# Six first rows in place of four, and a reordered closing, in a two-layer graph network kernel

## The edit

The first rows become six; two of them are summed in the two banks of `again`, which are free until then. The first three chunks are native in place of two. The first block of x and the first chunk are each loaded in one transfer, x by ScalarE's queue. In the closing the statistics of the first 14 rows are taken in pairs; `complete`, `add_x`, `measure`, `root`, `invert`, the normalisation and the stores move to other places in the lists. All else in the diff passes the sizes and the indices of the pairs through.

```diff
-FIRST = 4
+FIRST = 6
+BANKS = 4
+NATIVE = 3
+PAIRED = 14
+LATER = 6
+BACKLOG = 9
...
+        self.groups = [[r, r + 1] for r in range(0, PAIRED, 2)] + [[r] for r in range(PAIRED, blocks)]
+        self.group_of = {r: g for g, rows in enumerate(self.groups) for r in rows}
...
+        def bank_of(r):
+
+            if r < FIRST:
+                return one[:, r, :] if r < BANKS else again[:, r - BANKS, :]
+            return one[:, (r - FIRST) % BANKS, :]
...
# sync: first transfers and stores
-            sp.dma_start(side[:, 0, :HALF * P], x_n[0, :, :HALF * P]).then_inc(x_half_in, 16)
-            sp.dma_start(a_raw[:, 0, 0, :], a_t[0, :, 0, :]).then_inc(a_half_in, 16)
-            sp.dma_start(a_raw[:, 0, 1, :], a_t[0, :, 1, :]).then_inc(a_in[0], 16)
-            sp.dma_start(side[:, 0, HALF * P:], x_n[0, :, HALF * P:]).then_inc(x_in[0], 16)
...
-                if c.kind == CLOSE and n + 1 == row_ends(c.row) and c.row >= 5:
-                    store(c.row - 5)
-                if n > 0 and (c.kind != CLOSE or not c.home):
+                if c.kind == CLOSE and n + 1 == row_ends(c.row) and c.row >= BACKLOG:
+                    store(c.row - BACKLOG)
+                if c.kind != CLOSE or not c.home:
                     load(n)
...
# scalar: first transfer, closing
+            act.dma_start(side[:, 0, :], x_n[0, :, :]).then_inc(x_in[0], 16)
             nc.scalar.preload_act_table(ACT.Sqrt)
...
             for w, i in plan.order:
-                if i == 1 and w >= 3:
-                    normalise(w - 3)
-                if i == 1:
-                    seed_b2(w)
                 if w == 0 and i == 2:
                     round_h(last_row)
-                if i == 3 and w >= 2:
-                    root(w - 2)
+                if i == 2 and w >= LATER:
+                    normalise(w - LATER)
+                if i == 3:
+                    seed_b2(w)
+                if i == 3 and w % 2 == 0 and w >= 4:
+                    root(w // 2 - 2)
                 if plan.at[w, i] in plan.made:
                     round_chunk(plan.at[w, i])
-            normalise(blocks - 3)
-            for w in range(blocks - 2, blocks):
-                root(w)
+            for w in range(blocks - LATER, blocks):
+                g = plan.group_of[w]
+                if w == plan.groups[g][0] and w >= PAIRED - 2:
+                    root(g)
                 normalise(w)
...
# vector: closing
                 if i == 1 and w >= 2:
+                    complete(w - 2)
+                if i == 2 and w >= 3:
+                    measure(w - 3)
+                if i == 2 and w % 2 == 1 and w >= 5:
+                    invert((w - 5) // 2)
+                if i == 2 and w >= 2:
                     add_x(w - 2, range(TILES // 2))
-                if i == 2 and w >= 2:
-                    measure(w - 2)
-                if i == 3 and w >= 1:
-                    complete(w - 1)
-                if i == 3 and w >= 2:
-                    invert(w - 2)
                 if plan.at[w, i] in plan.made:
                     rest_of_chunk(plan.at[w, i])
+            measure(blocks - 3)
+            complete(blocks - 2)
+            invert(plan.group_of[blocks - 3])
             add_x(blocks - 2, range(TILES // 2))
             measure(blocks - 2)
-            invert(blocks - 2)
+            invert(plan.group_of[blocks - 2])
             complete(last_row)
...
# tensor
+                    elif n == plan.first[s] and s[0] == "again":
+                        pe.wait_ge(s_made, FIRST)
```

More of the change, by code:

```diff
@@ L73, in __init__ @@
             for half in range(CHUNKS):
-                self.chunks.append(Chunk(kind, r, kb, half, [("one", r)], None, r == 0 and kb == 0))
+                self.chunks.append(Chunk(kind, r, kb, half, [("one", r)], None, len(self.chunks) < NATIVE))
         for r in range(FIRST, blocks):
@@ L202, in gnn_kernel @@
         b2_sb = sb("b2_sb", [P, D])
-        stats = sb("stats", [P, 2, 3 * TILES])
+        stats = sb("stats", [P, 2, 2 * 3 * TILES])
         eps = sb("eps", [P, 1])
[L205 to L210, removed]
+        guess = sb("guess", [P, 2 * TILES])
+        newton = sb("newton", [P, 2 * TILES])
+        inverse = sb("inverse", [P, 2, 2 * TILES])
+        shift = sb("shift", [P, 2, 2 * TILES])
+        one = psum("one", [P, BANKS, BLOCK])
         two = psum("two", [P, BLOCK])
@@ L216, in gnn_kernel @@
         zeros_set, eps_set = sem("zeros_set"), sem("eps_set")
-        x_half_in, a_half_in = sem("x_half_in"), sem("a_half_in")
         x_in = [sem(f"x_in{g}") for g in rows]
@@ L263, in out_bank, with of_group, inverse_of, shift_of @@
         def out_bank(w, pair):
-            bank = small[:, :] if w == last_row and pair == 1 else one[:, w % FIRST, :]
+            bank = small[:, :] if w == last_row and pair == 1 else one[:, w % BANKS, :]
             return bank[:, pair * 2 * D:(pair + 1) * 2 * D]
+        def bank_of(r):
+            if r < FIRST:
+                return one[:, r, :] if r < BANKS else again[:, r - BANKS, :]
+            return one[:, (r - FIRST) % BANKS, :]
+        def of_group(g):
+            n = len(plan.groups[g]) * TILES
+            return stats[:, g % 2, :3 * n].rearrange("p (t c) -> p t c", c=3), n
+        def inverse_of(w, t):
+            at = w % 2 * TILES + t if w < PAIRED else t
+            return inverse[:, plan.group_of[w] % 2, at:at + 1]
+        def shift_of(w, t):
+            at = w % 2 * TILES + t if w < PAIRED else t
+            return shift[:, plan.group_of[w] % 2, at:at + 1]
         def by_turns(pair_of_tiles):
@@ L335, in _ @@
                     sp.dma_start(b2_sb[:, :], b2).then_inc(w2_in, 16)
-            for w in range(blocks - 5, last_row):
+            for w in range(blocks - BACKLOG, last_row):
                 store(w)
@@ L355, in round_x @@
             def round_x(kb):
-                if kb == 0:
-                    act.wait_ge(x_half_in, 16)
                 act.wait_ge(x_in[kb], 16)
@@ L378, in seed_b2 @@
                     act.wait_ge(w2_in, 32)
-                if w < FIRST:
-                    act.wait_ge(s_made, blocks - FIRST + w + 1)
+                if w < BANKS:
+                    act.wait_ge(s_made, max(r for r in rows[FIRST:] if (r - FIRST) % BANKS == w) + 1)
                 else:
-                    act.wait_ge(residual_made, w - FIRST + 1)
+                    act.wait_ge(residual_made, 2 * (w - BANKS) + 2)
                 for pair in range(2) if w == last_row else [None]:
@@ L387, in seed_b2 @@
                         act.wait_ge(h_lo_made, blocks)
-                    bank = one[:, w % FIRST, :] if pair is None else out_bank(w, pair)
+                    bank = one[:, w % BANKS, :] if pair is None else out_bank(w, pair)
                     tiles = bank.rearrange("p (t d) -> p t d", d=D)
@@ L391, in seed_b2, with root @@
                         .then_inc(b2_seeded, 1)
-            def root(w):
-                if w == 0:
+            def root(g):
+                if g == 0:
                     act.wait_ge(eps_set, 1)
-                act.wait_ge(measured, w + 1)
-                spread = stats[:, w % 2, :].rearrange("p (t c) -> p t c", c=3)[:, :, 2]
-                nc.scalar.activation(guess[:, :], spread, ACT.Sqrt, bias=eps[:, 0:1], scale=1.0 / D)\
+                act.wait_ge(measured, plan.groups[g][-1] + 1)
+                of_tiles, n = of_group(g)
+                nc.scalar.activation(guess[:, :n], of_tiles[:, :, 2], ACT.Sqrt, bias=eps[:, 0:1], scale=1.0 / D)\
                     .then_inc(rooted, 1)
             def normalise(w):
-                act.wait_ge(shift_made, w + 1)
+                act.wait_ge(shift_made, plan.group_of[w] + 1)
                 for t in range(TILES // 2 if w == last_row else TILES):
                     last = nc.scalar.activation(x_again[:, w, t * D:(t + 1) * D], residual_tile(w, t),
-                                                ACT.Identity, scale=inverse[:, w % 2, t:t + 1],
-                                                bias=shift[:, w % 2, t:t + 1])
+                                                ACT.Identity, scale=inverse_of(w, t), bias=shift_of(w, t))
                 last.then_inc(result_made, 1)
+            act.dma_start(side[:, 0, :], x_n[0, :, :]).then_inc(x_in[0], 16)
             nc.scalar.preload_act_table(ACT.Sqrt)
@@ L464, in take_s @@
                     dve.wait_ge(h_summed, r)
-                nc.vector.tensor_copy(s_sb[:, :], one[:, r % FIRST, :]).then_inc(s_made, 1)
+                nc.vector.tensor_copy(s_sb[:, :], bank_of(r)).then_inc(s_made, 1)
             def rest_of_h(r):
@@ L499, in measure @@
             def measure(w):
+                at = w % 2 * 3 * TILES if w < PAIRED else 0
                 for pair in range(TILES // 2):
                     dve.wait_ge(residual_made, 2 * w + pair + 1)
-                    last = nc.vector.bn_stats(stats[:, w % 2, 6 * pair:6 * pair + 6], residual_pair(w, pair))
```

(34 more changed lines are left out.)

## What the kernel has to compute

```python
def _layernorm(x, axis=-1, eps=1e-05):
    m = jnp.mean(x, axis=axis, keepdims=True)
    v = jnp.var(x, axis=axis, keepdims=True)
    return (x - m) / jnp.sqrt(v + eps)

def _L0_gnn_ref(x, A, W1, b1, W2, b2):
    h = jax.nn.relu(jnp.matmul(A, jnp.matmul(x, W1)) + b1)
    h = jax.nn.relu(jnp.matmul(A, jnp.matmul(h, W2)) + b2)
    return h

x = _layernorm(x + _L0_gnn_ref(x, adj, W1, b1, W2, b2), axis=-1)
```

## Baseline

| what | before |
|---|---|
| median of 3 runs | 1459.42 us |
| the profiled execution, and its span | 1459.31 us, 1457.5 us |
| TensorE matmuls, busy | 1437.5 us (99%) |
| VectorE, busy | 1065.5 us (73%) |
| ScalarE, busy | 893.6 us (61%) |
| DMA | 435.50 MB, mean 299 GB/s |

### Profiler output for the unedited kernel

One profiled execution on the slowest core, in us unless ns is written; L12 is line 12 of the kernel. 1 busy time (PEld: TensorE's weight loads), 2 busy tenths in 40 slices (PEclk: granted clock), 3 DMA queues, 4 the chain that ended last, 5 costly groups with the idle time before them and its releaser, 6 DMA issues.

```text
span 1457.5 us, 16793 instructions
## 1 busy us (share of the span) xinstructions
PE 1437.5 (99%) x6390; PEld 1177.5 (81%) x6390; DVE 1065.5 (73%) x1071; ACT 893.6 (61%) x937; POOL 0.2 (0%) x4
## 2 busy tenths in 40 slices
PE   8999999999999999999999999999999999999997
PEld 6788888888888888888888888888888888888665
DVE  6999987777777776766767676666666567667777
ACT  6788876666566655665556565555555546555775
POOL 0000000000000000000000000000000000000000
PEclk9999999999999999999999999999999999999999
DMA  9999999998898888888888888878887879888893
GB/s 367 408 408 408 403 326 328 327 329 320 293 307 298 302 282 281 302 274 292 271 273 285 273 268 276 268 262 277 267 265 262 249 247 321 316 302 326 286 296 110
DMA packets 123776, 435.50 MB, mean 299 GB/s; under 512 B 13744, under 2 KB 14768, under 8 KB 123696
## 3 DMA queue, kind: packets, MB, share of 16 engines
q1 hardware_dynamic: 123552, 434.30, 85.9%
q10 hardware_dynamic: 144, 0.13, 0.0%
HBM read 430.18 MB, written 4.19 MB: 298 GB/s over the span
## 4 chain that ended last, share of the span: by engine, by line
PE 90%; DVE 5%; ACT 3%; DMA 2%; issue 0%; SPq 0%; ACTq 0%
PE one L615 15%; PE one L616 15%; PE one L617 15%; PE again L615 8%; PE again L616 8%; PE again L617 8%; PE two L615 7%; PE two L616 7%; PE two L617 7%; DVE a_lo L447 3%; DMA a_raw<-a_t 2%; ACT x_again L405 1%; ACT a_hi L348 1%; PE small L625 1%; DVE stats L502 1%; DVE side L486 1%
## 5 line engine op out<-in xcount | busy, mean ns | idle before, releaser
L447 DVE TENSOR_TENSOR a_lo<-a_raw,a_hi 128x1024 fp32r<-128x1024 f32 x783 | 950.6, 1224 | 367.7 <-ACT a_hi L348 331.7
L348 ACT CAST a_hi<-a_raw 128x1024 fp32r<-128x1024 f32 x783 | 825.3, 1056 | 512.0 <-PE two L617 357.7
L615 PE MATMUL one<-a_hi,x_lo 128*128 128x512 f32 x1012 | 396.1, 391 | 2.2 <-DVE a_lo L447 1.9
L616 PE MATMUL one<-a_hi,x_hi 128*128 128x512 f32 x1012 | 393.9, 389 | 0.0
L617 PE MATMUL one<-a_lo,x_hi 128*128 128x512 f32 x1012 | 393.9, 389 | 0.0
L615 PEld LDWEIGHTS one<-a_hi,x_lo 128*128 128x128 f32 x1012 | 189.9, 188 | 45.8 <-DVE a_lo L447 4.3
L617 PEld LDWEIGHTS one<-a_lo,x_hi 128*128 128x128 f32 x1012 | 189.9, 188 | 39.7
L616 PEld LDWEIGHTS one<-a_hi,x_hi 128*128 128x128 f32 x1012 | 190.1, 188 | 38.3
L615 PE MATMUL again<-a_hi,h_lo 128*128 128x512 f32 x554 | 219.2, 396 | 0.1
L617 PE MATMUL again<-a_lo,h_hi 128*128 128x512 f32 x554 | 215.8, 390 | 0.0
L616 PE MATMUL again<-a_hi,h_hi 128*128 128x512 f32 x554 | 215.7, 389 | 0.0
(11 more groups left out here) (65 smaller groups left out, 309.3 us busy)
## 6 DMA issues: line engine op xcount, KB each, us to landing
a_raw<-a_t SPq DMA_DIRECT2D x794, 512.0 KB, 5.1
x_again<-x_n SPq DMA_DIRECT2D x16, 256.0 KB, 3.8
side<-x_n SPq DMA_DIRECT2D x15, 256.0 KB, 7.6
out<-x_again SPq DMA_DIRECT2D x15, 256.0 KB, 5.4
h_lo_place<-a_t SPq DMA_DIRECT2D x6, 512.0 KB, 7.1
x_hi_place<-a_t SPq DMA_DIRECT2D x3, 512.0 KB, 6.2
a_raw<-a_t SPq DMA_DIRECT2D x2, 256.0 KB, 3.6
side<-x_n SPq DMA_DIRECT2D x2, 128.0 KB, 3.3
```

The source lines that it names most:

```text
L348: nc.scalar.copy(hi(n), raw(n)).then_inc(a_hi_made, 1)
L447: nc.vector.tensor_tensor(lo(n), raw(n), hi(n), ALU.subtract).then_inc(a_lo_made, 1)
L615: nc.tensor.matmul(total(s), lo_of[:, c.kb, k], hi(n)[:, t, :], start=begins, stop=False)
L616: nc.tensor.matmul(total(s), hi_of[:, c.kb, k], hi(n)[:, t, :], start=False, stop=False)
```

## Forecast, written ahead of the run

The matrix engine was taken as the limit nearly everywhere, with only the start and the closing to win: 1459.4 - 9.8 (closing) - 2.0 (start and six rows) + 0.5 (end) = 1448.1 us; predicted 1448 us, range 1443 to 1454.

## Measured

New time over old: 0.9891, so faster.

The changed kernel takes 1443.38 us (median of 4 runs, 1443.24 to 1443.45) against 1459.42 us before (1458.53 to 1459.48): ratio 0.9891, 95% interval 0.9874 to 0.9908, or 16.0 us less. The profiled execution took 1443.24 us, with a span of 1441.3 us against 1457.5.

The account below looks back on a forecast made before the run.

Parts of the forecast that it names:

- TensorE is full nearly everywhere: Whole kernel: the matrix engine is the limit nearly everywhere, never idle between 80 and 120 us; only start and closing can win.
- the sum stands behind the row's splits: Closing: VectorE makes the sum after preparing the row's remaining chunks, so it is ready about a microsecond before TensorE asks.
- the statistics are delayed: Closing: the statistics come rows later, part of the reordering credited with 8.8 us and about 1 us more.
- two rows share one chain of small operations: Closing: one chain of five small VectorE operations serves two rows, part of the same 8.8 us and about 1 us.
- 8.8 us of waits: Closing: TensorE's 13 waits for VectorE's sum, 8.8 us in all, were all to be saved.
- 1 us of drains: Closing: about 1 us more was to be saved for drains around TensorE's waits for the sum.
- The start and the six rows: Start: whole first transfers and a third unsplit chunk save about 1.5 us; six rows per column of x save 0.5 us.
- The extra chunks: Six first rows: 16 more chunks loaded and split where VectorE has a quarter of its time free, nothing on the path.
- The opposite case: Extra splits fall where VectorE is not free and the closing stays paced by VectorE: some 1468 us; chance of slower 0.05.
- The end: Last row: its sum stands behind one more chain on VectorE, adding about 0.5 us.

## Looking back

### Why the prediction was right in direction and short in size

**The main cause.** The kernel takes 16.0 us less, 1443.4 against 1459.4, and about 12 of them come from one move: each normalisation in ScalarE's list of the closing (the last two columns of the second layer) stands a row or more later, so that the shift it needs, which VectorE works out from the row's statistics, was made long before. Before, ScalarE stood about 1.35 us per row at a normalisation until VectorE had made its shift; the rounding of the next chunk stood behind it, VectorE then stood 1.40 us for that chunk, and the sum for TensorE and the next shift came late in turn, once around in 7.70 us. With this move alone in the kernel before, the time fell from 1459.31 to 1447.06 us, a row to 6.75 us, and VectorE waited for no rounded chunk any more. With the move taken back by one row in the changed kernel it rose to 1448.45 us.

**What bounds the kernel.** The prediction said that TensorE is full nearly everywhere and that only the start and the closing have something to win. That held: 3.5 us came ahead of the closing rows and 12.65 us in them.

**The closing, mechanism.** The prediction gave as reasons that the sum stands behind the row's splits in place of between them, that the statistics are delayed, and that two rows share one chain of small operations. The delay was right, in the normalisation's place. The first and the third brought nothing: with the sum alone put back the kernel took 1443.81 us, and with single statistics, the old place of the sum and only the normalisation later it took 1443.3 us. The sum was indeed ready about a microsecond ahead, as forecast (0.9 us ahead of the product at 1390.56 us), but the place was not the reason: put back, the sum of the same row was ready 1.8 us ahead. That the gain came all the same was in part luck: the move that counted was in the diff beside those that were reasoned about. The prediction took the wait that TensorE shows (for the sum) for the thing to mend; what held the sum up was two steps behind it, on ScalarE. The Trainium skill, page "PSUM — Partial Sum Buffer", section Engine vs sequencer instructions, says that the queues of ScalarE and VectorE are strictly first in, first out; the trace agrees, as the roundings started at 1389.02 us, right behind the seed, the normalisation and its wait of 1.35 us.

**The closing, size.** The prediction took off 8.8 us of waits and 1 us of drains, 9.8 in all; the closing rows gave 12.65. Of the waits 8.3 us went, as 0.5 us stayed at the last row; what else the rows lost, put at 1 us as drains, was about 4.4 us. The term was mis-sized because the waits for one operation are not all that a row can lose. The measure is the pace: 7.70 us before for every row, after it 6.73 to 6.76 us for nine of the twelve rows and 6.37 us for three, whose first chunk was split ahead and whose shorter matmul work the old pace hid. 9 x 0.95 + 3 x 1.33 = 12.5 us.

**The start and the six rows.** The prediction gave them 1.5 and 0.5 us. With the closing of before and the rest changed the kernel took 1455.72 us, 3.6 us less than before; with four first rows in the changed kernel it took 1444.71 us, so the six rows are worth 1.3 us and the start about 2.3; by the traces of before and after alone the split is 1.6 and 1.8. Both terms were right in sign and small in size.

**The extra chunks.** The prediction said that 16 more loads and splits lie off the path. That held, with 16 more loads and 15 more splits (798 against 783), as a third chunk is native: VectorE worked 355 us in place of 337 between 160 and 600 us, and TensorE was busy 440 of 440 in both. The opposite case, that the extra splits are waited for, was priced at some 1468 us; its own terms, 16 x 1.22 = 19.5 us on top of 1459.4, make 1479 us when all are waited for, so that price does not follow from them.

**The end.** The prediction added 0.5 us at the end, for one more chain of small operations on VectorE ahead of the last row's sum. From the fourteenth product with W2 to the end it was 17.49 us before and 17.41 after, so nothing came back.

**The range.** 1443.4 us lies inside 1443 to 1454 by 0.4 us only; the misses in size all went the same way, 11.3 us forecast against 16.0.

### What to carry to other kernels

When the busy engine waits for an operation of a second engine, follow that engine's list back before pricing the wait: here the operation was late because the list stood for a third engine, which stood for the second, and one move of a normalisation behind an older result did what a rewritten closing did. Price such a loop by its pace (the time from one round's mark to the next, against the work that the busy engine has in a round), not by the sum of one wait. This fits the loop of one row; with a fresh shift needed once in two rows, the forecast that two rows' time is slack enough missed by 5 us, so such a case is to be measured. And a wait alone proves nothing: 13.8 us of it on ScalarE cost nothing once the waiting operation no longer closed the loop.

### What was not expected of the hardware

With only the normalisation later VectorE was expected to bound a row at 6.85 us by the durations of its operations. It kept up with 6.75 us and even waited up to 0.5 us for TensorE in a row. Its records overlap: in the kernel before, the split that began at 1390.10 us lasts 1.23 us by its record, and the next operation began at 1391.24, 1.14 us later. A round of 7.70 us there has 1.40 us of waiting, which leaves 6.30 us of work, 0.55 less than the durations had made. Adding record durations made VectorE's load look larger than it was.
